# A decoder layer on one core: a weight mask and two loads moved behind the row gathers, the output product among the last sums, expert results in quarters and halves

## The diff under test

The mask of the down weights on GpSimd moves from before the first row gather to between the first and the second. The loads of `w_k` and `w_qT` wait until two row gathers have landed, and share a semaphore; so do those of `w_down` and `w_out`. The output product goes tile by tile: half of tile 0 is done before the last transposes of the first half, tiles 0 to 2 before the transposes of the second half, tile 3 behind them. The expert results come back in quarters of two tiles, are added by quarters and normalised by halves; the three spreads of scales use PSUM banks 4 to 7 instead of 0 and 1 and stand among the first transposes and scores; the second half's transposes follow the first queries.

```diff
-            load(w_raw[2], inp["w_down"], "ld_down")
-            load(w_out[:, :, 0:D], inp["w_out"], "ld_out")
+            load(w_raw[2], inp["w_down"], "ld_late")
+            load(w_out[:, :, 0:D], inp["w_out"], "ld_late")
...
             sp.wait_ge(s["xT_psum"], 2)
-            load(w_k, inp["w_k"], "ld_k")
+            sp.wait_ge(s["ld_rows"], 32)
+            load(w_k, inp["w_k"], "ld_kq")
             sp.wait_ge(s["hn_stored"], 48)
-            load(w_qT, inp["w_qT"], "ld_qT")
+            load(w_qT, inp["w_qT"], "ld_kq")
...
-            for half in range(2):
+            for part in range(4):
                 for k in range(2):
-                    at = 1 + k * T + half * HALF
-                    load(y_got[k][:, half * HALF_TILES:(half + 1) * HALF_TILES, :], moe_out[at:at + HALF, :].rearrange("(i p) d -> p i d", p=P), f"gathered{half}")
+                    at = 1 + k * T + part * 2 * P
+                    load(y_got[k][:, 2 * part:2 * part + 2, :], moe_out[at:at + 2 * P, :].rearrange("(i p) d -> p i d", p=P), f"gathered{part}")
             load(w_q, inp["w_q"], "ld_q")
...
-            pool.wait_ge(s["spread_done"], 2)
-            pool.wait_ge(s["ld_down"], 16)
-            pool.tensor_tensor(w_raw[2], w_raw[2], down_mask.unsqueeze(1).to_broadcast([P, KD, FF]), ALU.mult).then_inc(s["masked"], 1)
-
             def gather_rows(index):
                 pool.indirect_dma_start(row_in, None, hn_rows[:, :], bass.IndirectOffsetOnAxis(index, 0)).then_inc(s["ld_rows"], 16)
 
             pool.wait_ge(s["routed"], 2)
             pool.wait_ge(s["hn_stored"], 48)
             gather_rows(row_of[:, 0:1])
+            pool.wait_ge(s["spread_done"], 2)
+            pool.wait_ge(s["ld_late"], 32)
+            pool.tensor_tensor(w_raw[2], w_raw[2], down_mask.unsqueeze(1).to_broadcast([P, KD, FF]), ALU.mult).then_inc(s["masked"], 1)
             pool.wait_ge(s["xT_psum"], 2)
             gather_rows(row_of[:, 1:2])
...
-            rstd("eps3", "rstd_x1", 1, slice(0, TILES))
+            for half in range(2):
+                rstd("eps3", "rstd_x1", half + 1, half_tiles[half])
...
-            for m in range(3):
+            def take_scales(m):
                 act.wait_ge(s["spread_psum"], 3 + m)
+                bank = (4, 6, 4)[m]
                 width = (FCH, FCH, KD)[m] * P
-                nc.scalar.activation(scale_rows[m], ps[:, 0:2, :].rearrange("p a b -> p (a b)")[:, 0:width], ACT.Identity).then_inc(s["spread_done"], 1)
-
-            for half in range(2):
+                nc.scalar.activation(scale_rows[m], ps[:, bank:bank + 2, :].rearrange("p a b -> p (a b)")[:, 0:width], ACT.Identity).then_inc(s["spread_done"], 1)
+
+            def take_result_half(half):
                 act.wait_ge(s["x1T_psum"], 2 * half + 2)
                 nc.scalar.activation(x1T[:, 1, half * HALF:(half + 1) * HALF], ps[:, 4 * half + 1, :], ACT.Identity).then_inc(s["x1T_done"], 1)
-                if half == 0:
-                    act.wait_ge(s["rstd_x1"], 1)
...
+            take_scales(0)
+            take_result_half(0)
+            take_scales(1)
+            take_scales(2)
             mean_squares(0, 0, 1, 2, 3)
+            take_result_half(1)
             mean_squares(1, 0, 1)
...
-            for half in range(2):
-                dve.wait_ge(s[f"gathered{half}"], 32)
-                tiles = range(half * 4, half * 4 + 4)
-                for k in range(2):
-                    for n, i in enumerate(tiles):
-                        if k:
-                            dve.wait_ge(s["x1_sum"], half * TILES + n + 1)
-                        nc.vector.scalar_tensor_tensor(x[:, i, :], y_got[k][:, i, :], prob[:, i, k:k + 1], x[:, i, :], ALU.mult, ALU.add).then_inc(s["x1_sum"], 1)
-                for n, i in enumerate(tiles):
-                    dve.wait_ge(s["x1_sum"], half * TILES + n + 5)
-                    nc.vector.bn_stats(bn[:, i, :], x[:, i, :]).then_inc(s["bn3"], 1)
...
-            variances("bn3", "eps3", slice(0, TILES))
+            def add_results(part):
+
+                dve.wait_ge(s[f"gathered{part}"], 32)
+                tiles = range(2 * part, 2 * part + 2)
+                for k in range(2):
+                    for i in tiles:
+                        if k:
+                            dve.wait_ge(s["x1_sum"], 2 * part + i + 1)
+                        nc.vector.scalar_tensor_tensor(x[:, i, :], y_got[k][:, i, :], prob[:, i, k:k + 1], x[:, i, :], ALU.mult, ALU.add).then_inc(s["x1_sum"], 1)
+                for i in tiles:
+                    dve.wait_ge(s["x1_sum"], 2 * part + i + 3)
+                    nc.vector.bn_stats(bn[:, i, :], x[:, i, :]).then_inc(s["bn3"], 1)
+
+            def take_result_half(half):
+                dve.wait_ge(s["x1T_psum"], 2 * half + 1)
+                nc.vector.tensor_copy(x1T[:, 0, half * HALF:(half + 1) * HALF], ps[:, 4 * half, :]).then_inc(s["x1T_done"], 1)
+
+            add_results(0)
+            add_results(1)
+            variances("bn3", "eps3", half_tiles[0])
+            add_results(2)
             dve.wait_ge(s["rstd_x1"], 1)
-            normalise("x1_done", slice(0, HALF_TILES))
-            dve.wait_ge(s["x1T_psum"], 1)
-            nc.vector.tensor_copy(x1T[:, 0, 0:HALF], ps[:, 0, :]).then_inc(s["x1T_done"], 1)
-            normalise("x1_done", slice(HALF_TILES, TILES))
-            dve.wait_ge(s["x1T_psum"], 3)
-            nc.vector.tensor_copy(x1T[:, 0, HALF:T], ps[:, 4, :]).then_inc(s["x1T_done"], 1)
+            normalise("x1_done", half_tiles[0])
+            take_result_half(0)
+            add_results(3)
+            variances("bn3", "eps3", half_tiles[1])
+            dve.wait_ge(s["rstd_x1"], 2)
+            normalise("x1_done", half_tiles[1])
...
+            take_scores(0)
+            add_epsilon(0)
             dve.wait_ge(s["spread_done"], 5)
-            add_epsilon(0)
-            take_scores(0)
+            take_result_half(1)
             scale_scores(0)
...
+            SPREAD_BANKS = (4, 6, 4)
...
-            def project_out(half):
-
-                pe.wait_ge(s["ymT_done"], (half + 1) * CI)
-                for i in range(HALF_TILES):
-                    tile = half * HALF_TILES + i
-                    for c in range(CI):
-                        ins = nc.tensor.matmul(ps[:, tile, 0:DE], ymT[half][:, c, i * P:(i + 1) * P], w_out[:, c, :],
-                                               start=(c == 0), stop=(c == CI - 1))
+            def project_out(tile, cs):
+
+                half, i = divmod(tile, HALF_TILES)
+                pe.wait_ge(s["ymT_done"], half * CI + cs[-1] + 1)
+                for c in cs:
+                    ins = nc.tensor.matmul(ps[:, tile, 0:DE], ymT[half][:, c, i * P:(i + 1) * P], w_out[:, c, :],
+                                           start=(c == 0), stop=(c == CI - 1))
+                if cs[-1] == CI - 1:
                     ins.then_inc(s["out_psum"], 1)
...
+                    if unit == UNITS - 1:
+                        pe.wait_ge(s["ld_late"], 32)
+                        project_out(0, (0, 1))
...
             sum_states(UNITS - 1)
-            pe.wait_ge(s["ld_out"], 16)
-            project_out(0)
+            project_out(0, (2, 3))
+            project_out(1, range(CI))
+            project_out(2, range(CI))
             pe.wait_ge(s["ym_done"], TILES)
             transpose_gated(1, range(CI))
-            project_out(1)
+            for tile in range(3, TILES):
+                project_out(tile, range(CI))
...
-            for m in range(3):
+
+            def spread_scales(m):
+
                 pe.wait_ge(s["counted"], 1 + m)
-                if m:
-                    pe.wait_ge(s["spread_done"], 2 + m)
-                spread_diagonals(diag[m], (FCH, FCH, KD)[m], 0)
-            pe.wait_ge(s["kv_out"], kv[0])
-            pe.wait_ge(s["spread_done"], 5)
+                if m == 2:
+                    pe.wait_ge(s["spread_done"], 3)
+                else:
+                    pe.wait_ge(s["kv_out"], kv[0] - 4 + 2 * m)
+                spread_diagonals(diag[m], (FCH, FCH, KD)[m], SPREAD_BANKS[m])
+
+            spread_scales(0)
...
             transpose_x1(0)
-            pe.wait_ge(s["ld_q"], 16)
+            spread_scales(1)
+            pe.wait_ge(s["kv_out"], kv[0])
             pe.wait_ge(s["x1T_done"], 2)
             scores_of(0)
+            spread_scales(2)
+            pe.wait_ge(s["ld_q"], 16)
+            queries_of(0, 0, 1, 2, 3)
+            pe.wait_ge(s["spread_done"], 5)
             transpose_x1(1)
-            queries_of(0, 0, 1, 2, 3)
             queries_of(1, 0, 1, 2, 3)
             scores_of(1)
```

More of the change, by code:

```diff
@@ L217, in build @@
             scan_done hc_done y_summed ym_done ymT_psum ymT_done out_psum dve_chain ld_cols tables res_done sumsq3 hn_done hn_stored
-            win_scaled routing routing_psum ld_out logit_sub y_free marked route_psum
+            win_scaled routing routing_psum logit_sub y_free marked route_psum
```

(10 more changed lines are left out.)

## The computation

```python
x = _layernorm(x + mamba_moe(x))       # state-space block, then top-2 of 8 experts; only moe_out is added
x = _layernorm(x + cross_attention(x, ctx))  # 16 heads of 128, 64 context tokens per batch
x = _layernorm(x + fp8_ffn(x))         # weights and tokens gathered by index, rounded to fp8, width 704
```

```python
mamba_out = y @ out_proj_w.T                 # 1024 x 512 times 512 x 256
residual = mamba_out + residual
flat = rmsnorm(residual, ln_ff_w).reshape(T, D)
probs = softmax(flat @ router_w.T)           # 8 experts
topv, topi = top_k(probs, 2)
g, u = flat @ w1[e].T, flat @ w3[e].T        # 704 wide
yexp = (silu(g) * u) @ w2[e].T
moe_out = sum over the two chosen experts of topv * yexp
```

## The kernel as it stood

| | |
|---|---|
| median of 3 runs | 676.55 us (674.85 to 676.79) |
| the profiled execution | 673.63 us, of which the span shown is 671.8 us |
| busy, share of the span | PE 89%, PEld 68%, DVE 70%, ACT 58%, POOL 44% |
| granted TensorE clock, mean | 0.977 of full speed |
| chain that ended last, by engine | PE 55%, ACT 19%, DVE 10%, DMA 7%, issue 5%, POOL 3% |
| scan stage, about | 81 to 243 us |
| output product and routing, about | 243 to 274 us |
| experts, about | 274 to 478 us |
| results back, first normalisation, about | 478 to 500 us |
| attention and feed-forward | from 500 us |

### One profiled run, no edit

One profiled execution on the slowest core, in us unless ns is written; L12 is line 12 of the kernel. 1 busy time (PEld: TensorE's weight loads), 2 busy tenths in 40 slices (PEclk: granted clock), 3 DMA queues, 4 the chain that ended last, 5 costly groups with the idle time before them and its releaser, 6 DMA issues.

```text
span 671.8 us, 10803 instructions
## 1 busy us (share of the span) xinstructions
PE 594.8 (89%) x3597; PEld 455.5 (68%) x3597; DVE 469.8 (70%) x775; ACT 392.0 (58%) x861; POOL 293.1 (44%) x229
## 2 busy tenths in 40 slices
PE   5999787888787899989899999999979999999773
PEld 2554676777776787678798889899844555655441
DVE  6989989999899966624325543542462788998986
ACT  4689899999999926323214231311535566578641
POOL 6020199998899986123321234243111233333301
PEclk9999799999999999889899999999989999999997
DMA  7001551211111116414224441411520000000001
GB/s 270 2 0 33 180 238 48 63 49 56 39 64 47 32 48 236 152 75 157 90 99 157 165 155 41 153 45 31 173 94 0 1 0 0 1 1 1 1 0 63
DMA packets 18127, 51.42 MB, mean 77 GB/s; under 512 B 3714, under 2 KB 9475, under 8 KB 16420
## 3 DMA queue, kind: packets, MB, share of 16 engines
q1 hardware_dynamic: 15108, 41.43, 17.7%
q0 software_dynamic: 2688, 7.34, 3.5%
q10 hardware_dynamic: 288, 2.10, 0.8%
HBM read 45.95 MB, written 4.92 MB: 76 GB/s over the span
## 4 chain that ended last, share of the span: by engine, by line
PE 55%; ACT 19%; DVE 10%; DMA 7%; issue 5%; POOL 3%; POOLq 0%; SPq 0%; DVEq 0%; ACTq 0%
PE ps L1995 12%; ACT arena L618 10%; PE ps L2003 8%; ACT arena L629 7%; PE ps L2064 7%; PE ps L2053 4%; PE ps L2085 3%; DMA moe_out<-arena,result_now 3%; PE ps L1852 2%; PE ps L1654 2%; PE ps L1663 2%; POOL arena L413 2%; DMA arena<-hn_rows,row_of 1%; PE ps L1675 1%; DMA arena<-hn_rows,row_now 1%
## 5 line engine op out<-in xcount | busy, mean ns | idle before, releaser
L413 POOL TENSOR_TENSOR arena<-arena 128x1024 f32<-128x1024 f32 x64 | 151.1, 2373 | 43.2 <-DVE arena L1218 38.3
L1218 DVE TENSOR_TENSOR_SCAN arena<-arena,ps 128x1024 f32<-128x1024 f32 x64 | 146.0, 2285 | 11.8 <-POOL arena L413 7.2
L1995 PEld LDWEIGHTS ps<-arena 128*128 128x128 f32 x924 | 106.4, 192 | 5.5 <-issue 4.2
L1995 PE MATMUL ps<-arena 128*128 128x128 f32 x924 | 107.7, 276 | 1.0 <-DVE arena L1315 0.3
L1809 PE MATMUL ps<-ident,arena 128*128 128x128 f32 x512 | 70.1, 282 | 29.6 <-ACT arena L629 20.7
L796 ACT ACTIVATE arena<-ps 128x256 f32<-128x256 f32 x63 | 24.1, 383 | 111.2 <-PE ps L1995 111.1
L618 ACT ACTIVATE arena<-arena,a_neg 128x510 f32<-128x510 f32 x128 | 84.5, 708 | 6.4 <-DVE arena L1218 6.4
L1809 PEld LDWEIGHTS ps<-ident,arena 128*128 128x128 f32 x512 | 56.7, 143 | 42.4 <-ACT arena L629 40.4
L629 ACT ACTIVATE arena<-arena,b_tok 128x512 f32<-128x512 f32 x128 | 84.3, 708 | 0.0
L1827 PE MATMUL ps<-ident,arena 128*128 128x128 f32 x512 | 66.5, 273 | 0.5 <-POOL arena L413 0.5
L2003 PE MATMUL ps<-arena 128*128 128x256 f32 x252 | 61.1, 394 | 0.0
(11 more groups left out here) (289 smaller groups left out, 998.2 us busy)
## 6 DMA issues: line engine op xcount, KB each, us to landing
arena<-in_w_moe SPq DMA_DIRECT2D x8, 2176.0 KB, 9.2
arena<-c_dram SPq DMA_DIRECT2D x32, 256.0 KB, 3.2
arena<-in_w_o ACTq DMA_DIRECT2D x1, 2048.0 KB, 8.7
arena<-in_w_qT SPq DMA_DIRECT2D x1, 2048.0 KB, 11.1
arena<-moe_out SPq DMA_DIRECT2D x4, 512.0 KB, 5.6
arena<-in_w_q SPq DMA_DIRECT2D x1, 2048.0 KB, 11.4
x<-in_x SPq DMA_DIRECT2D x2, 512.0 KB, 4.5
arena<-in_w_in SPq DMA_DIRECT2D x2, 512.0 KB, 5.7
```

Source lines behind the costliest of these rows:

```text
L413: pool.tensor_tensor(in_chunks(hC[:, unit % 2, :]), in_chunks(h[:, unit % 2, :]), c_bc[:, m % C_BUFS, :].unsqueeze(1).to_broadcast([P, 2, ...
L1218: nc.vector.tensor_tensor_scan(h[:, k, :], dA[:, k, :], ps[:, 2 * k:2 * k + 2, :].rearrange("p a b -> p (a b)"), 0.0, ALU.mult, ALU.add).t ...
L1995: ins = nc.tensor.matmul(ps[:, bank, c * P:(c + 1) * P], w13[:, k, chunk * P:(chunk + 1) * P], xT[:, k, :], start=(k == 0), stop=(k == KD ...
```

## Measured

The kernel now needs 1.6% less time.

The changed kernel takes 665.53 us (median of 4 runs, 664.02 to 665.89) against 675.84 us before (4 runs, 674.85 to 676.79): ratio 0.9843, 95% interval 0.9820 to 0.9867, so 10.3 us faster. 15 us had been forecast, with a range of 657 to 668.

The account below looks back on a forecast made before the run. The prediction took the critical chain of waits before, at and after the experts as the bound: 4 + 4 + 7 = 15 us off 676.55, taken as 662 us since some gather gain may return as a wait; range 657.0 to 668.0.

Parts of the forecast that it names:

- The output product: Before the experts: two of 16 product steps move into TensorE's wait and a tile covers ScalarE's copy, part of 4 us.
- the half tile: Output product: two of the first half's 16 steps, about 0.9 us, move into TensorE's wait for the last state.
- the covered copy: Output product: a whole tile covers the 0.84 us that TensorE waits for ScalarE's copy.
- The mask: Routing: without the GpSimd mask the 2.58 us DVE step gives back about 2.3 us; mask fits GpSimd's 3.87 us wait.
- The loads: Second row gather: key and query-weight loads issued after it free about 4 us; expert work covers the third gather.
- the result stage: After the experts: quarters and halves give 5 to 5.5 us; with part of the first score block's gain, 7 us.
- The way to the other side: Moved loads delay third gather and store, mask holds second gather, late second half stalls DVE: 680 us; slower 0.03.

## Review

### Why the prediction was right in its side, and a third of the forecast gain did not come

**The main cause** is the rearranged stage between the experts and the attention. From the last expert result to the first scores it went from 26.1 to 19.8 us, and from the first score block to the second from 19.9 to 18.5, 7.7 us together between the second trace of the kernel before and that of the changed kernel. Put into the kernel before alone it gave 5.9 us of time (670.75 against 676.63 us, interval of the ratio 0.9901 to 0.9946, which is 3.7 to 6.7 us), more than half of the 10.3 us by which the changed kernel is faster (665.53 against 675.84). The forecast had 7 us for this stage by the same mechanism: quarters let DVE start earlier (3.5 us after the issue of the loads instead of 5.6), the first half is normalised before the last quarter is added, and scale spreads fill TensorE's idle time. No run separates the quarters from the new order of the spreads. The first score block fell from 6.05 us (5.47 in a second trace) to 3.43 us, as the granted clock there rose from 0.50 to 1.00, from 1.2 to 2.4 GHz, when TensorE no longer idled ahead of it. Mechanism and size were about right.

**The output product was put at 1.7 us** (0.9 for the half tile, 0.84 for the covered copy). The direction holds: with the old order the changed kernel took 667.64 us, some 2 us more, though the ranges touch. The base was wrong. The trace that was read showed the stage in 17.1 us; a second trace of the same kernel showed 24.2, with a stall in which ScalarE, TensorE and DVE get each other's signals late by up to several microseconds. Every other trace of a kernel that gathers the up weights during the product, seven in all, has it. The new order shortens the stage to 20.7 us with the stall in it.

**The mask was the step that failed most.** Its move was put at 2.3 us of gain: the 2.58 us step of DVE would be short, and the mask would lie in GpSimd's wait between two gathers. The step is short, 0.29 us. But the wait of GpSimd was not a wait of DVE: in the new place the mask held another DVE step, which took 3.69 us instead of 0.22, ahead of the signals that TensorE's first row transposes need. TensorE's transposes came 5.1 us after the gather, instead of 2.9 with the mask put back, and TensorE, idle for 2.27 us, then ran the first expert tile in 6.02 us instead of 5.17, at a granted clock of 0.71 from 284 to 288 us; with the mask put back the clock was 1.00 over the whole tile. With the mask alone put back, the changed kernel took 662.65 us (661.86 to 663.50) instead of 665.53: the move costs 2 to 3 us. There too a DVE step of the routing was held beside the mask, for 2.29 us where its neighbour takes 0.17, so the gain of 2.2 us in the routing is real (13.9 us with the mask put back, 11.7 in the changed kernel); the first tile lost 3.6 (17.0 against 13.4 us from the first row gather to the first result) and the experts behind it 1.2. The Trainium skill's page "SBUF — State Buffer", section "SBUF: two separate sides", says that a GpSimd operation that reads SBUF and a DVE operation with two SBUF inputs take one shared port pair in turn: the one that starts first has it for its whole length. The held steps of the kernel before and of the changed one have two SBUF inputs and end within 0.2 us of the mask, so by that rule the traces agree; only the record of the DVE step at 276.71 us begins before that of the mask at 277.45, where the rule would let the first one through. The step of 2.29 us that was held with the mask put back, an integer shift of `count_i`, has one SBUF input only, so two inputs are not what all held steps have in common.

**The loads were put at 4 us** for TensorE's wait of 2.39 us for the second row gather and the slow product behind it (4.25 us instead of 2.75). Both are in both traces of the kernel before (2.35 and 4.38 us in the second) and in neither of the changed kernel. But with the loads issued early again the changed kernel took 665.54 us (663.77 to 668.31), the same. The step that failed is that this price was added to that of the mask as if the two were independent. The early loads held the gather as long as before, 9.6 us from its issue to its use instead of 9.4; but behind the wait that the moved mask makes TensorE's granted clock was 0.58 (280.4 to 284.2 us), and the expert tile that it runs meanwhile began 3.1 us behind the gather's issue instead of 1.9, so that 1.25 us of waiting was left, and the clock behind it stayed full. The interval of that run (0.9758 to 0.9884) leaves room for a gain or loss of some 4 us, so a small gain of the move stays possible.

**The effects don't add up.** The result stage alone takes 670.75 us, and with product and loads on top 662.65, 8.1 us less; yet from the changed kernel the two are worth 2 us and nothing. Between the traces of the first two the product stage is 3.6 us shorter, the routing 1.0 longer, the first tile 2.7 and the experts 1.6 us shorter. So where the mask is in its old place a gain shows behind the first gather, in the stages that the loads bear on. With the mask in its new place DVE, not TensorE or the gather, decides when the first tiles start, which can hide it. How much of this is the loads is not shown: the first tile also differed by 2.7 us between two traces (18.8 and 16.1 us) whose instructions are the same up to there. That the time fell inside the range of 657 to 668 us is therefore in part luck: of the four terms the result stage came out nearly as forecast, the product on a wrong base, the mask with the other sign, and the loads at nothing that could be measured in the changed kernel.

**The way to the other side** (a third gather and a store held by the moved loads) did not occur: in the changed kernel's timeline the second and the third row tile are transposed, at 290.4 and 298.1 us, without a wait, and the store between them lets GpSimd go on 3 us after its issue.

### What to carry to other kernels

Where the results of one stage come back from DRAM, cut the load, the sums and the normalisation so that the next stage's engine can start on the first part, and put its small independent products into its idle time: here 5.9 us, a part of it through the clock (the first score block, 6.05 to 3.43 us). Before a GpSimd operation is moved into "free" time, look at the DVE steps beside the new place as well as at GpSimd's own wait. Before a stage is priced from one trace, take a second one: two traces of the same kernel differed here by 7.1 us in the product stage. And two waits close behind each other are not to be priced one by one: when the first grew here, the second shrank from 2.4 to 1.25 us.

### What the runs showed of the hardware that was not expected

While the rows of the gate and up weights are gathered, twelve indirect DMAs of 128 rows issued 1.25 us apart, signals between the other engines can come microseconds late: in the second trace of the kernel before ScalarE's copies waited 2.2, 1.5 and 1.5 us for transposes that TensorE's rows show as done, and in the changed kernel DVE got a tile at 257.3 us that TensorE's rows end at 252. With the six gathers of the up weights issued behind the second row gather, the product stage fell from 20.7 to 16.1 us and the kernel from 665.53 to 659.52 us. So those gathers at that time make the stall, or most of it: one trace of that kernel was taken, but all four of its executions (658.57 to 661.97 us) are faster than any of the changed kernel (664.02 to 665.89). By which path they hold the signals is open, as is why one execution of the kernel before escaped it. Records are also missing there: of the 192 landing records of the weight gathers (16 for each of twelve) the trace that escaped has all, the seven with the stall have 51 to 109, and the one with the up weights later, where the stall is nearly gone, has 105. The Trainium skill's page "NOTIFIC — the notification-queue block", section "Interfaces", names one possibility, that backpressure of the block that writes trace records can stall an engine; no run here tells that from a delay in the kernel's own semaphores.
